# Two normalizations and one turn of a sequence-layer kernel: first two blocks centred before the scale, products of group 29 inside group 28, running sums moved from GpSimd to VectorE

## The diff under test

Three parts, and some reordering that goes with them.

- First two blocks: instead of x * rstd and then + (-mean * rstd), VectorE first forms x - mean for three chunks ahead (center), which needs no rstd, and then multiplies by rstd (norm). The row shift of these blocks is gone. The statistics matmuls of block 1 come after the q projection's fifth tile rather than inside q_first(0), and four of its eight squares go to VectorE. The load of the last quarter of the k and v weights comes ahead of x of block 2; the statistics of block 2 and their squares come later.
- Turn at group 28: p1 of group 29 moves ahead of p5(28), and p2 of group 29 moves from group 29 to the place ahead of p7(28), with its seed on ScalarE in group 28; p6(1) moves into group 0. The combination of weight pair 29 moves from group 0 to group 1.
- Running sums of the second normalization in the loop: for each of the six blocks, 7 sums of x1 and 8 of its squares, which GpSimd did, are done by VectorE, at the end of its work for the groups 5 to 8 and 15 to 18. GpSimd does nothing in the loop any more.

```diff
--- before.py
+++ after.py
@@ -73,7 +73,6 @@
 APPLY_AT = ({10: (0,), 14: (1, 2), 15: (3, 4), 16: (5, 6), 17: (7,)},
             {22: (0,), 23: (1,), 24: (2,), 25: (3, 4), 26: (5, 6), 27: (7,)})
 TURN_AT = (5, 13, 21)
-STATS_AT = {5: (0, 1), 6: (2, 3), 7: (4, 5, 6, 7)}
 SUM_AT = {30: (0,), 31: (1,)}
 LOADX_AT = ({1: (0, 1), 2: (2, 3)}, {9: (0,), 10: (1,), 11: (2,), 12: (3,)})
...
          (4, 0): (18, 19), (4, 1): (20, 21), (5, 1): (22, 23), (5, 2): (24,), (6, 2): (25,), (6, 3): (26,)}
-LATE = {0: 29, 2: 30, 3: 31}
+LATE = {1: 29, 2: 30, 3: 31}
...
-                    T.wait_ge(s_sqp, 8 * i + c + 1)
+                    if i == 1 and c >= 4:
+                        T.wait_ge(s_sqv, c - 3)
+                    else:
+                        T.wait_ge(s_sqp, 8 * i + c + 1)
...
                             mm.then_inc(s_mmg, 1)
-                    if i == 0 and c in STATS_AT:
-                        stats_first(1, STATS_AT[c])
...
             stats_first(0, range(CK))
             q_first(0)
-            for j in range(4, CK):
+            qproj(0, 4)
+            stats_first(1, range(CK))
+            for j in range(5, CK):
...
                     context(n - 1)
-                    if s == (0, 0, 0, 0, 0, 0, 1)[i]:
+                    if s == (0, 1, 0, 0, 0, 0, 1)[i]:
                         stats(i + 1)
...
                     p6(0)
+                    p6(1)
                     p7(0)
                 elif idx == 28:
                     p4(G - 1)
                     p3(G - 1)
                     p2(G)
+                    p1(G + 1)
                     p5(G)
                     p6(G)
-                    p1(G + 1)
+                    p2(G + 1)
                     p7(G)
                 else:
                     if G != 1:
                         p5(G)
                     p4(G - 1)
-                    p6(G)
+                    if G != 1:
+                        p6(G)
                     p3(G - 1)
                     for o in range(2):
                         if n + 1 < NSB and o == 0 and idx == ROWS_AT[o]:
                             stats2(2 * n + 2 + o)
-                    if G != 1:
+                    if G != 1 and idx != 29:
...
                 square(0, c)
             rows(0)
-            for c in range(CK):
+            evict_q(0, 0)
+            evict_q(0, 1)
+            for c in range(4):
                 square(1, c)
-            evict_q(0, 0)
+            for j in range(2, 5):
+                evict_q(0, j)
             mean_sq(1)
-            evict_q(0, 1)
-            evict_q(0, 2)
             rstd_of(1)
-            for j in range(3, CK):
+            for j in range(5, CK):
                 evict_q(0, j)
             for j in range(CK):
...
                 for s in range(NSUB):
                     evict_kv(0, s, jt)
-                    square(2, 4 * (jt - 2) + s)
             for i in range(1, 7):
...
                 for s in range(NSUB):
                     for jt in range(4):
                         evict_kv(i, s, jt)
+                        if i == 1 and s == 0:
+                            square(2, 2 * jt)
+                            square(2, 2 * jt + 1)
                         if i <= 5 and s >= 2:
                             square(i + 2, 4 * (s - 2) + jt)
-                    if s == (0, 0, 0, 0, 0, 0, 1)[i]:
+                    if s == (0, 1, 0, 0, 0, 0, 1)[i]:
                         rows(i + 1)
...
                     copy_u3(G - 1)
-                if G < NGRP and G != 1:
+                if G < NGRP and G != 1 and idx != 29:
                     seed(G)
...
                 if G >= 1 and kind(G - 1) == 1:
                     evict_21(G - 1)
+                if idx == 28:
+                    seed(G + 1)
...
                                        ALU.mult, ALU.subtract).then_inc(s_rowv, 1)
+                if i < 2:
+                    return
                 V.wait_ge(s_rstd, i + 1)
...
                                     ALU.add).then_inc(s_kacc, 1)
+
+            def square_first(c):
+                V.wait_ge(s_xa[1], 16)
+                V.wait_ge(s_mmst, 1)
+                V.tensor_tensor(xsq[c][:, :], xa[1][:, c, :], xa[1][:, c, :], ALU.mult).then_inc(s_sqv, 1)
+
+            def centered(i, c):
+                return xf0[:, c, :] if i == 0 else tmp[(8 * i + c) % 3][:, :]
+
+            def center(i, c):
+                n = 8 * i + c
+                if c == 0:
+                    V.wait_ge(s_mmst, i + 1)
+                if i == 0:
+                    V.wait_ge(s_sqp, c + 1)
+                elif c >= 3:
+                    V.wait_ge(s_lnx, n - 2)
+                V.scalar_tensor_tensor(centered(i, c), mean_bank(i)[:, :], -1.0 / C,
+                                       (xf0 if i == 0 else xa[1])[:, c, :],
+                                       ALU.mult, ALU.add).then_inc(s_pa1, 1)
+
+            def norm(i, c):
+                n = 8 * i + c
+                if c == 0:
+                    V.wait_ge(s_rstd, i + 1)
+                V.wait_ge(s_pa1, n + 1)
+                V.tensor_tensor(lnx[i][:, c, :], centered(i, c), rstd[:, :], ALU.mult).then_inc(s_lnx, 1)
+
+            def first_blocks(i):
+                lead = 3
+                rows(i)
+                for c in range(lead):
+                    center(i, c)
+                for c in range(CK):
+                    norm(i, c)
+                    if c + lead < CK:
+                        center(i, c + lead)
 
             def apply(i):
...
                                     ALU.add).then_inc(s_xadd2, 1)
+
+            def xsum_row(b, j):
+                xb = x1[b % 4]
+                if j == 1:
+                    V.wait_ge(s_xadd2, 7 * b)
+                    if b == 1:
+                        V.wait_ge(s_pst[5], 16 * SLOT.count(5))
+                    if b >= 2:
+                        V.wait_ge(s_lnx2, by_dve(b - 1))
+                    V.wait_ge(s_x1, 8 * b + 2)
+                    V.tensor_tensor(rowA[b % 2][:, :], xb[:, 0, :], xb[:, 1, :],
+                                    ALU.add).then_inc(s_xadd2, 1)
+                else:
+                    V.wait_ge(s_x1, 8 * b + j + 1)
+                    V.wait_ge(s_xadd2, 7 * b + j - 1)
+                    V.tensor_tensor(rowA[b % 2][:, :], rowA[b % 2][:, :], xb[:, j, :],
+                                    ALU.add).then_inc(s_xadd2, 1)
+
+            def sadd2(b, j):
+                V.wait_ge(s_sq2, 8 * b + j + 1)
+                if j == 0:
+                    V.wait_ge(s_lnx2, by_dve(b - 1))
+                    V.tensor_copy(rowB[b % 2][:, :], hl2[:, j % 4, :]).then_inc(s_sadd2, 1)
+                else:
+                    V.wait_ge(s_sadd2, 8 * (b - 2) + j)
+                    V.tensor_tensor(rowB[b % 2][:, :], rowB[b % 2][:, :], hl2[:, j % 4, :],
+                                    ALU.add).then_inc(s_sadd2, 1)
 
             def split_first(b):
...
                 cast_first(c)
             V.memset(dmat[:, :, :], 0.0)
-            rows(0)
-            apply(0)
+            first_blocks(0)
+            for c in range(4, CK):
+                square_first(c)
             for i in range(1, NBLK):
                 if i >= 2:
                     sums_of(i)
                 if i == 7:
                     for q in MID:
                         combine_weights(q)
-                rows(i)
-                apply(i)
+                if i == 1:
+                    first_blocks(1)
+                else:
+                    rows(i)
+                    apply(i)
                 for q in AFTER.get(i, ()):
                     combine_weights(q)
...
                     add_22f(G)
                     add_12u(G)
+                if more:
+                    for o in range(2):
+                        for j in PROJ_AT[o].get(idx - 1, ()):
+                            if j >= 1:
+                                xsum_row(nxt + o, j)
+                            sadd2(nxt + o, j)
                 if n >= 1 and idx == 0 and now:
...
             load_wkv(1)
             load_wkv(2)
+            load_wkv(3)
             load_x(2)
-            load_wkv(3)
             for q in range(6):
...
             load_pair(30)
             load_pair(31)
-            for g in range(NGRP + 1):
-                n, idx = g // GPS, g % GPS
-                nxt = 2 * n + 2
-                if n + 1 < NSB:
-                    for o in range(2):
-                        for j in PROJ_AT[o].get(idx - 1, ()):
-                            if j >= 1:
-                                xsum2(nxt + o, j)
-                            sadd2(nxt + o, j)
 
```

More of the change, by code:

```diff
@@ L277, in build_nc @@
         s_sqp = S("s_sqp")
+        s_sqv = S("s_sqv")
         s_sadd = S("s_sadd")
@@ L1007, in sums_of @@
                     if c == 0:
-                        V.wait_ge(s_sqp, 8 * i + 1)
+                        V.wait_ge(s_sqp, 8 * i - 3)
                         V.tensor_copy(sums[:, :], xsq[0][:, :]).then_inc(s_sadd, 1)
@@ L1017, in sums_of @@
```

(4 more changed lines are left out.)

## The program it belongs to

```python
h = layernorm(x)                                   # eps 1e-5, no scale or bias
q, k, v = split(h @ w_qkv.T); q, k = relu(q), relu(k)      # 16 heads of 64
z = 1 / (sum_n(k) . q + eps)                       # linear attention
x = x + ((q . (k^T v)) * z) @ w_proj.T + b_proj
h = layernorm(x)
x = x + relu(h @ w1 + b1) @ w2 + b2                # w1 1024 x 4096, w2 4096 x 1024
```

## The kernel as it stood

| what | before |
| --- | --- |
| time, median of 3 (range) | 1319.95 us (1319.62 to 1320.31) |
| the profiled execution's own time | 1318.41 us |
| its span on the slowest core (cores 1313.7 to 1317.3) | 1317.3 us |
| busy: TensorE, VectorE, ScalarE, GpSimd | 1283.5 (97%), 947.7 (72%), 527.4 (40%), 162.9 (12%) us |
| the chain that ended last | TensorE 86%, VectorE 7%, issue 5% |
| GpSimd running sums, 128x512 float32, mean of one (line 1530) | 1299 ns x42 |
| VectorE add of a PSUM bank into x1, mean of one (line 1296) | 685 ns x320 |
| a group of 28 matmuls, one after the other, as a piece of the chain | 6.04 us |
| one of its seven products, worked out: 6.04 / 7 | 0.86 us |
| two projections of a group, as a piece of the chain (16 matmuls) | 3.45 us |
| granted clock of TensorE, stretches of the loop | 1.00 |

### Profiler output for the unedited kernel

One profiled execution on the slowest core, in us unless ns is written; L12 is line 12 of the kernel. 1 busy time (PEld: TensorE's weight loads), 2 busy tenths in 40 slices (PEclk: granted clock), 3 DMA queues, 4 the chain that ended last, 5 costly groups with the idle time before them and its releaser, 6 DMA issues.

```text
span 1317.3 us, 22043 instructions; the slowest of 8 cores (1313.7 to 1317.3 us)
## 1 busy us (share of the span) xinstructions
PE 1283.5 (97%) x6084; PEld 580.5 (44%) x6084; DVE 947.7 (72%) x1655; ACT 527.4 (40%) x887; POOL 162.9 (12%) x166
## 2 busy tenths in 40 slices
PE   5999999999999999999999999999999999999998
PEld 2444444444443444444344444434444443444443
DVE  4359766888369877878777787877778787667556
ACT  3344444443563616242171624217162421422420
POOL 4000000010243050320005031000503100000000
PEclk8999999999999999999999999999999999999999
DMA  9998778777882946355683635478363447655545
GB/s 164 181 168 234 156 203 244 192 116 211 247 255 48 288 131 207 104 159 154 206 266 124 205 105 162 151 209 264 124 206 103 133 148 222 196 157 149 159 148 184
DMA packets 75892, 233.19 MB, mean 177 GB/s; under 512 B 7808, under 2 KB 18048, under 8 KB 73856
## 3 DMA queue, kind: packets, MB, share of 16 engines
q1 hardware_dynamic: 59760, 199.28, 47.6%
q0 software_dynamic: 16016, 32.51, 16.2%
HBM read 209.74 MB, written 54.53 MB: 201 GB/s over the span
## 4 chain that ended last, share of the span: by engine, by line
PE 86%; DVE 7%; issue 5%; ACT 1%; DMA 0%; DVEq 0%; ACTq 0%; another core or an unknown queue 0%
PE PB L552 51%; PE PB L423 17%; PE PB L502 7%; PE PB L410 6%; DVE x L1296 2%; PE PB L434 1%; PE PB L482 1%; DVE tmp L1189 1%; DVE raw L1199 1%; PE PB L395 1%; DVE hB L1267 1%; DVE hB L1256 1%; DMA xf<-xB 0%; DVE hB L1285 0%; PE PB L373 0%
## 5 line engine op out<-in xcount | busy, mean ns | idle before, releaser
L552 PE MATMUL PB<-hB,ring 128*128 128x512 bf16 x1792 | 405.4, 379 | 8.9 <-DVE x L1296 6.6
L552 PEld LDWEIGHTS PB<-hB,ring 128*128 128x128 bf16 x1792 | 173.5, 98 | 226.2 <-issue 20.5
L1296 DVE TENSOR_TENSOR x<-x,PB 128x512 f32<-128x512 f32 x320 | 215.5, 685 | 70.7 <-PE PB L552 67.9
L552 PE MATMUL PB<-raw,ring 128*128 128x512 bf16 x1024 | 241.4, 380 | 2.5 <-DVE hB L1256 1.4
L831 ACT ACTIVATE PB<-PB 128x512 f32<-128x512 f32 x128 | 74.5, 582 | 408.4 <-PE PB L552 408.2
L552 PE MATMUL PB<-lnT,ring 128*128 128x512 bf16 x768 | 182.0, 380 | 2.1 <-DVE lnT L1211 1.9
L552 PEld LDWEIGHTS PB<-raw,ring 128*128 128x128 bf16 x1024 | 99.7, 98 | 125.2 <-issue 6.6
L552 PEld LDWEIGHTS PB<-lnT,ring 128*128 128x128 bf16 x768 | 74.8, 98 | 94.9 <-issue 6.1
L423 PE MATMUL PB<-wv_sb,lnx 128*128 128x512 bf16 x512 | 115.7, 379 | 0.5 <-DMA wv_sb<-wkvL 0.5
L423 PE MATMUL PB<-wk_sb,lnx 128*128 128x512 bf16 x512 | 114.9, 379 | 0.0
L410 PE MATMUL PB<-lnx,wq_sb 128*128 128x512 bf16 x448 | 99.6, 379 | 0.2 <-ACT qout L765 0.2
(11 more groups left out here) (136 smaller groups left out, 1367.8 us busy)
## 6 DMA issues: line engine op xcount, KB each, us to landing
ring<-wsc SPq DMA_DIRECT2D x128, 640.0 KB, 4.0
ring<-wsc SPq DMA_DIRECT2D x128, 256.0 KB, 2.7
wsc<-prep SPq DMA_DIRECT2D x32, 896.0 KB, 10.6
prep<-wpair POOLq DMA_DIRECT2D x32, 512.0 KB, 8.6
x<-xB SPq DMA_DIRECT2D x32, 512.0 KB, 8.0
outT<-x SPq DMA_DIRECT2D x64, 256.0 KB, 5.8
qsc<-qout SPq DMA_DIRECT2D x16, 512.0 KB, 7.8
xa<-xB POOLq DMA_DIRECT2D x7, 1024.0 KB, 17.5
```

The lines of the kernel that those rows point to most:

```text
L552: mm = T.matmul(bank[:, :], ring[G % NRING][:, W_OF[i], k, :], moving(G, i, k), start=(start and k == 0), stop=(k == 3), skip_group_check= ...
L1296: V.tensor_tensor(xb[:, d, :], xb[:, d, :], bank[:, :], ALU.add).then_inc(sem, 1)
```

## A guess before measuring

TensorE, busy for 97% of the span, was taken as the bound. Sums +20 us, less 4.5 won (start -2.5, turn about -2), gave +15: 1334 us, range 1319 to 1345, slower with chance 0.80.

## Timing with the edit

The kernel now needs 1.4% more time.

| | before | changed |
| --- | --- | --- |
| time, median | 1319.95 us (1319.62 to 1320.31) | 1337.38 us (1337.23 to 1338.14) |
| ratio to before | 1 | 1.0137 (95% interval 1.0124 to 1.0149) |
| span of the slowest core | 1317.3 us (core 7) | 1336.4 us (core 4) |
| busy VectorE, GpSimd (slowest core) | 947.7, 162.9 us | 989.2, 59.8 us |

What follows compares the result with a forecast made beforehand.

Steps and rivals of the forecast that it cites:

- the sums: Running sums on VectorE between add_11(G) and add_22u(G) make TensorE wait: 6.7 us each of three times round the loop, 20 us.
- the turn: At group 28 the moved products fill TensorE's wait for the tile sums, 2.2 us in four waits: about -2 us.
- the start: First two blocks: centring beside ScalarE's functions and no row shift bring TensorE's work forward, -2.5 us in all.
- Sums of group 8: Group 8 has no projection behind it; its sums on VectorE were expected to cost 1.5 us.
- Of group 15: About 1.6 us of new wait after group 15, where TensorE already waits for VectorE's adds.
- Of group 16: Sums of 2.6 us don't fit 0.9 us of slack before add_22u: 1.7 us of new TensorE wait.
- Of group 18: Group 18 has no projection behind it; its sums on VectorE were expected to cost 1.9 us.
- The groups that absorb theirs (5, 6, 7 and 17): In groups 5 to 7 and 17 VectorE was expected to absorb the added sums.
- first half: Start: centring three chunks beside ScalarE's two functions, without the row shift, brings the first q matmul 1.3 us earlier.
- The other half: Start: about 1 us more won where both first blocks were paced by VectorE.

## Afterwards

### Why the prediction was right on the sums and the turn, and wrong on the start

The kernel became 17 us slower because the running sums, moved from GpSimd to VectorE, stand in VectorE's program ahead of operations that TensorE waits for. With all sums back on GpSimd, and the new start and turn kept, the kernel took 1317.8 us, the time of the kernel before (1318.5 beside it) within the interval. With half of the sums on VectorE, in the groups that leave it time (5, 6, 7 and 17), it took 1317.5. With all sums on VectorE but the four of group 18 moved into a wait of VectorE, it took 1330.7 us and not 1337.4. So it is the place, not the amount. By stages the changed kernel loses 19.6 us through the sums, wins 2.1 at the turn and loses 1.9 at the start, 19.4 in all, where +15 was forecast; the whole kernel measured 17.4 us more by the medians and 18 by the ratio.

Point by point:

- *The sums, forecast at 6.7 us for each time round the loop.* Measured 6.4 to 6.6 us, in the groups that were named. Sums of group 8: forecast 1.5, measured 1.58 (seen in group 9). Of group 15: 1.6 against 0.97 to 1.16 (group 16). Of group 16: 1.7 against 1.78 (group 17). Of group 18: 1.9 against 2.07 (group 19). The sum came out closer than the single terms, whose errors partly cancel. The reckoning was one line of arithmetic for each group; for group 16: from the end of add_11, VectorE's last addition into x1 in a group, to the end of add_22u, the addition that TensorE's product p4 waits for, VectorE needed 4.3 us, TensorE gave it about 5.2 (two projections and two products), and the sums (2.6 us by the forecast, 2.4 measured) don't fit into the 0.9 left. The sums of group 15 cost less than forecast: on core 7, in the first time round, the three sums of group 15 held VectorE for 1.53 us (543.75 to 545.28), but VectorE came to the additions just ahead of them 0.56 us earlier than before, counted from p4(14) (538.95 to 542.55 against 538.32 to 542.48); a tile sum on that way took 0.42 us, and 0.80 before, beside a sum of GpSimd. 1.53 - 0.56 is the 0.97 that group 16 lost.
- *The groups that absorb theirs (5, 6, 7 and 17).* The groups behind them (6, 7, 8 and 18), where a loss would show, lost nothing (under 0.01 us), and with half of the sums on VectorE, in these four alone, the time was that of before.
- *The turn, forecast at -2 us.* Measured -0.5 to -0.55 in each of four turns, and 1315.9 us, ratio 0.9981, with the turn alone against 1318.5 for the kernel before.
- *The start, forecast at -2.5 us, was the step that failed.* Its first half held: from the first statistics matmul to the first q matmul it took 11.2 us in place of 13.0, so 1.8 us were won where 1.3 had been counted (means of 32 starts of the new order and 16 of the old, all cores of the kernels profiled). The other half, "about 1 us more where both blocks were paced by VectorE", was not won; 3.7 us were lost up to the first denominator: 2.0 up to the q projection of the second block, 0.6 up to the first k tile, 1.1 after that. In sum +1.9 us, and 0.17% between the two timed kernels that differ in the start alone (the turn alone, and the new start with the turn). Beside the 1 us that did not come, the forecast put at nothing what the new order asks for earlier or delivers later: the weights of the q projection, TensorE's clock, and the statistics of the third block.

Where these 3.7 us go was read from the traces of all 48 starts, and not isolated by runs of their own: 1.5 us are waits for weights, some 0.5 the clock, 0.6 waits for VectorE in the second block, and 1.1 mostly a wait for VectorE's sums of the fourth. They add up over the means of all starts, not on each core. VectorE's and ScalarE's rows and the first q matmuls of the changed kernel:

```profile
16.07 1.87 DVE L1096 SCALAR_TENSOR_TENSOR xf<-PB,xf 128x512 f32<-128x512 f32 x3
...
17.07 0.63 ACT L759 ACTIVATE rstd<-var 128x512 f32<-128x512 f32 x1
17.87 0.69 DVE L1105 TENSOR_TENSOR lnx<-xf,rstd 128x512 bf16<-128x512 f32 x1
...
18.81 9.72 PE L398 MATMUL PB<-lnx,wq_sb 128*128 128x512 bf16 x32 [4.15 <-DVE lnx L1105]
...
28.73 1.89 PE L411 MATMUL PB<-lnx,wq_sb 128*128 128x512 bf16 x8 [0.19 <-ACT qout L771]
```

The three centrings run beside ScalarE's functions, and TensorE's wait is 4.15 us, where it was 5.87. But the 32 matmuls then take 9.7 us where 32 times 0.22 is 7.0, and not for a wait: the clock is halved just then. Stretches of core 7, before and then changed (from:to, length, busy us and count of PE, PEld, DVE, ACT and POOL, granted clock, DMA share, GB/s):

```profile
18.80:21.00 2.20, 0.18 (x1) 0.14 (x2) 2.20 (x4) 0.00 (x0) 1.86 (x4) 0.50 1.02 162
21.00:23.60 2.60, 2.60 (x7) 0.88 (x6) 2.60 (x6) 0.00 (x0) 0.72 (x2) 0.50 1.03 158
23.60:25.00 1.40, 1.40 (x8) 0.61 (x7) 1.40 (x3) 0.00 (x0) 0.00 (x0) 1.00 0.96 132
```

```profile
18.80:21.00 2.20, 2.19 (x6) 0.83 (x7) 2.20 (x5) 0.00 (x0) 0.77 (x2) 0.50 0.96 153
21.00:23.60 2.60, 2.60 (x8) 0.95 (x7) 2.60 (x5) 0.00 (x0) 0.00 (x0) 0.50 0.94 141
23.60:25.00 1.40, 1.40 (x7) 0.54 (x6) 1.40 (x3) 0.00 (x0) 0.00 (x0) 0.78 1.38 176
```

After its wait TensorE is granted 0.50 (1.2 GHz of 2.4) until about 23.6 us before and 24.2 us after the change. Starting earlier only puts more matmuls into that stretch (8 before, 14 after by the counts of PE in the first two rows), at a distance of 0.43 and not 0.22 us: 6 times 0.21, some 1.3 us of this core's gain, are given back. Over all starts it is less: the first 24 matmuls lose 2.3 us to the low clock in the new order and 1.8 in the old, on average.

The other losses are waits. The q tiles, now computed earlier, and the fifth above all, now ahead of the statistics, need parts of wq that have not landed yet: TensorE waits for wq in 25 of the 32 new starts, and in 1 of the 16 old ones, 1.5 us as a mean of the 32. In the second block VectorE's passes still set the pace: TensorE waited 0.15, 0.37 and 0.37 us for chunks of it on core 7, and twice 0.18 before; from the q projection of this block to the first k tile it takes 15.94 us in every new start and 15.31 in all but one of the old. ScalarE, now squaring between k tiles, can stand waiting for x while TensorE waits for its evictions. Core 4 of the changed kernel, its slowest, TensorE's timeline:

```profile
30.77 1.89 PE L411 MATMUL PB<-lnx,wq_sb 128*128 128x512 bf16 x8 [1.51 <-DMA wq_sb<-wqL]
...
112.80 1.89 PE L424 MATMUL PB<-wk_sb,lnx 128*128 128x512 bf16 x8 [1.95 <-ACT kt L781]
```

The wait for an eviction is not the main loss behind the first k tile: from there to the first denominator core 4 took 292.24 us and the other seven about 291.4, where 12 of the 16 old starts took 290.13, and a wait of about 1 us near this place also came on two cores of the kernel before. What 29 of the 32 new starts have, and none of the old, is a wait of TensorE at the statistics of the fourth block (numbered 3 from 0) for VectorE's split of that block's sums into two bfloat16 parts. Core 7, TensorE and VectorE of the changed kernel, then VectorE of the kernel before:

```profile
136.68 0.38 PE L384 MATMUL PB<-hl,onesA 128*128 128x512 bf16 x1 [0.78 <-DVE hl L1040]
...
135.75 0.69 DVE L1040 TENSOR_TENSOR hl<-sums,hl 128x512 bf16<-128x512 f32 x1
```

```profile
129.21 0.69 DVE L1029 TENSOR_TENSOR hl<-sums,hl 128x512 bf16<-128x512 f32 x1
```

The change puts the statistics of the third block later; VectorE takes up that block's row shift at 102.91 in place of 96.36 us, works without a pause from there to this split, and ends it 6.5 us later. This is most of the 1.1 us.

### What to carry to other kernels

An engine's idle share says nothing of whether it can take more work; what counts is the distance from the place of the new work to the next operation that the bottleneck waits for, against the time that the bottleneck leaves for it. Here VectorE was 28% idle, half of the sums were free and the other half cost their whole overhang. Before moving work onto an engine, list for each place the slack to the next such operation, and put the work into a wait of that engine: the same four sums cost 2.07 us at the end of a group, and nothing half a group earlier. And an earlier start into a stretch with a halved clock, or ahead of loads that have not landed, is not won time. Work that is put later in the order of an engine that then runs without a pause comes late at every step behind it, and the bottleneck can meet it a block later.

### What was not expected of the hardware

GpSimd's work beside VectorE did cost something, on some operations only. VectorE's lines with two bfloat16 inputs in on-chip memory that write hB (duration min/median/max in ns), of the kernel before:

```profile
L1277 DVE TENSOR_TENSOR hB<-hB x64: 417/425/1246, 437.2 to 1288.7; 128x512 bf16<-128x512 bf16 x64
...
L1285 DVE TENSOR_TENSOR hB<-hB x64: 417/420/1244, 437.8 to 1289.4; 128x512 bf16<-128x512 bf16 x64
```

and the same operations in the changed kernel, where GpSimd does nothing in the loop:

```profile
L1354 DVE TENSOR_TENSOR hB<-hB x64: 415/424/427, 436.6 to 1305.7; 128x512 bf16<-128x512 bf16 x64
...
L1362 DVE TENSOR_TENSOR hB<-hB x64: 415/418/421, 437.3 to 1306.4; 128x512 bf16<-128x512 bf16 x64
```

Nine of these 128 overlapped a sum of GpSimd in the kernel before and took 1.08 us on average; alone they take 0.42. The additions of a PSUM bank into x1 took 0.68 us on average in the 54 cases with an overlap, and as much without. That agrees with the Trainium skill, page "SBUF — State Buffer", section "Who interferes with whom": VectorE and GpSimd share one port pair as an exclusive lock, which an operation of VectorE needs when both its inputs lie in SBUF, and not when at most one does (outside its two-port modes). Six other operations of VectorE in the loop were held up too: three additions of line 1189, with both inputs in on-chip memory (1.28 against 0.69 us), and three of line 1270, with one such input (0.63 against 0.29); whether these ran in a two-port mode no row shows. In this kernel such collisions were far too few to pay for the move: the nine at 0.66 us make 6 us of VectorE's time, all fifteen 8.7, where the sums put 18 us on the kernel.
